# Half-size steps for VectorE, a last product in four column tiles, and moved look-ups in a one-core recommendation tower

## What was changed

VectorE's turns, comparisons (from block 0's rounds on) and reciprocals are each issued as two half-size instructions, one after the round before and one after the round that did the whole until now. The last product (256 to 1) is no longer one row of 512 columns, in blocks 0 to 2 two pieces of 256 columns; it is four tiles of 128 columns that write PSUM rows 0, 32, 64 and 96, and ScalarE copies 128x128 instead of 1x512. The wide look-up is done in blocks 0 and 1 instead of 0 and 2. VectorE makes 47 one-hot rows instead of 53 and ScalarE 69 instead of 63. MLP stages and id loads move by some rounds with this.

```diff
-WIDE_BLOCKS = (0, 2)
+WIDE_BLOCKS = (0, 1)
 ACT_MADE = {(0, WIDE_GROUP): (0, 2, 4, 6, 8), (1, 0): range(7), (1, 1): range(7), (1, 2): range(7),
-            (2, 0): range(5), (2, 1): range(6), (2, 2): range(6), (2, WIDE_GROUP): (0, 1, 2, 3, 4),
-            (3, 0): range(5), (3, 1): (0, 1, 2, 4), (3, 2): range(6)}
+            (1, WIDE_GROUP): (0, 1, 2, 3, 4), (2, 0): range(6), (2, 1): (0, 1, 2, 4), (2, 2): range(6),
+            (3, 0): range(6), (3, 1): range(8), (3, 2): range(8)}
...
-    {**spread_out(2, 0, 0, (2, 3, 2, 3, 2, 2, 3, 2, 3, 2)), **spread_out(2, 1, 12, (2,) * 12),
-     **spread_out(2, 2, 39, (2, 3, 2, 3, 2, 2, 3, 2, 3, 2))},
-    {**spread_out(2, WIDE_GROUP, 0, (4, 4, 4, 4, 4, 4, 3, 3)), **spread_out(3, 0, 8, (3,) * 8),
-     **spread_out(3, 1, 18, (3,) * 8), **spread_out(3, 2, 41, (3,) * 8)},
+    {**spread_out(1, WIDE_GROUP, 0, (4, 4, 4, 4, 4, 4, 3, 3)), **spread_out(2, 0, 8, (3,) * 8),
+     **spread_out(2, 1, 18, (3,) * 8), **spread_out(2, 2, 41, (3,) * 8)},
+    {**spread_out(3, 0, 0, (2, 3, 2, 3, 2, 2, 3, 2, 3, 2)), **spread_out(3, 1, 12, (2,) * 12),
+     **spread_out(3, 2, 39, (2, 3, 2, 3, 2, 2, 3, 2, 3, 2))},
...
-            def turn(b, g):
+            def turn(b, g, half):
 
                 dve.wait_ge(gathered[g - HOT_GROUPS], TURNS * 16 * sum((n, g) in GATHER_NO for n in range(b + 1)))
-                dve.transpose(window(b, g), x_rows[:, g - HOT_GROUPS, :, :].rearrange("p t e -> p (t e)")
-                              ).then_inc(cold_windows, 1)
+                turns = slice(half * TURNS // 2, (half + 1) * TURNS // 2)
+                turned = dve.transpose(window(b, g)[:, half * HALF:(half + 1) * HALF],
+                                       x_rows[:, g - HOT_GROUPS, turns, :].rearrange("p t e -> p (t e)"))
+                if half:
+                    turned.then_inc(cold_windows, 1)
+
+            def invert(b, half):
+                at = slice(half * LN // 2, (half + 1) * LN // 2)
+                dve.wait_ge(std_ready, b + 1)
+                inverted = dve.reciprocal(normed_sb[:, at], std_sb[:, at])
+                if half:
+                    inverted.then_inc(rstd_ready, 1)
...
+                    if i + 1 in TURNS_AFTER[b]:
+                        turn(*TURNS_AFTER[b][i + 1], 0)
                     if i in TURNS_AFTER[b]:
-                        turn(*TURNS_AFTER[b][i])
+                        turn(*TURNS_AFTER[b][i], 1)
                     for q, c in by_round(EQUALS[b]).get(i, ()):
-                        compare_ids(q, c)
+                        compare_ids(q, c, slice(GROUP // 2, GROUP))
+                    for q, c in by_round(EQUALS[b]).get(i + 1, ()):
+                        compare_ids(q, c, slice(0, GROUP // 2))
...
-            def last_product(b, at, first_part, last_part):
+            def last_product(b):
+
                 for c in range(M2):
                     pe.wait_ge(a2_ready, M2 * b + c + 1)
-                    if c == 0 and first_part:
+                    if c == 0:
                         take_misc(("out", b))
-                    last = pe.matmul(misc_ps[0:1, at], const("w3", c), a2[:, c, at], start=(c == 0), stop=(c == M2 - 1))
-                if last_part:
-                    last.then_inc(mlp_filled, 1)
+                    for q in range(QUADS):
+                        last = pe.matmul(misc_ps[QUAD * q:QUAD * q + 1, 0:LN], const("w3", c), a2[:, c, q * LN:(q + 1) * LN],
+                                         start=(c == 0), stop=(c == M2 - 1))
+                last.then_inc(mlp_filled, 1)
```

More of the change, by code:

```diff
@@ L145 @@
     by_act(1, 1, (19, 21, 22, 24, 25, 27, 28)) + by_act(1, 2, (30, 31, 33, 34, 36, 37, 39)) +
[L146 to L149, removed]
+    by_act(1, WIDE_GROUP, (41, 42, 44, 45, 47)),
+    by_act(2, 0, (1, 2, 4, 5, 7, 8)) + by_act(2, 1, (9, 11, 13, 18)) + by_act(2, 2, (30, 31, 33, 34, 36, 38)) +
+    at_rounds(3, 0, (43, 44, 45, 47), range(4)),
+    at_rounds(3, 0, (1, 3), (4, 5)) + by_act(3, 1, (4, 5, 7, 8, 12, 13, 14, 17)) +
+    by_act(3, 2, (28, 30, 31, 33, 34, 36, 38, 40)),
     []]
@@ L153 @@
     by_dve(1, 1, (27,)) + by_dve(1, 2, (39,)),
-    by_dve(2, 0, (0, 2, 4)) + by_dve(2, 1, (13, 18)) + by_dve(2, 2, (40, 43)),
-    by_dve(2, WIDE_GROUP, (0, 1, 2, 3, 4)) + by_dve(3, 0, (8, 9, 11)) + by_dve(3, 1, (13, 15, 18, 22)) +
-    by_dve(3, 2, (42, 44)),
+    by_dve(1, WIDE_GROUP, (1, 2, 3, 4, 5)) + by_dve(2, 0, (11, 12)) + by_dve(2, 1, (17, 19, 20, 21)) +
+    by_dve(2, 2, (43, 45)),
+    by_dve(3, 0, (4, 6)),
     []]
@@ L178 @@
      26: "middle_1_0_a", 27: "middle_1_1_a", 28: "middle_1_2_a", 29: "middle_1_3_a",
[1 row of a table removed]
-NORM_AFTER = [None, 14, 20, 7]
-IDS_AFTER = [{1: 5, 2: 6, 3: 7, 4: 8}, {1: 9, 3: 10, 4: 11}, {1: 12, 2: 13}, {}]
[1 row of a table added]
+NORM_AFTER = [None, 23, 14, 7]
+IDS_AFTER = [{1: 5, 2: 6, 3: 7, 4: 8}, {1: 9, 2: 10, 3: 11, 4: 12}, {1: 13}, {}]
 LATER_ROWS_AFTER = 8
@@ L301, in interaction_tower @@
         first_ids_h = startup[:, len(HOT) * P:len(HOT) * P + BS]
-        y_sb = h_sb[0:1, :]
+        y_sb = h_sb[:, 0:LN]
         def const(name, col=0):
@@ L607, in store_out @@
                 act.wait_ge(mlp_filled, mlp_count(b, "out"))
-                act.activation(y_sb, misc_ps[0:1, :], ACT.Copy).then_inc(y_ready, 1)
+                act.activation(y_sb, misc_ps[:, 0:LN], ACT.Copy).then_inc(y_ready, 1)
                 act.wait_ge(y_ready, b + 1)
-                act.dma_start(out[b * BS:(b + 1) * BS, :].rearrange("b o -> o b"), y_sb).then_inc(out_done, 16)
+                act.dma_start(out[b * BS:(b + 1) * BS, :].rearrange("(q n) o -> q (n o)", q=QUADS), y_sb[0:P:QUAD, :]
+                              ).then_inc(out_done, 16)
             def mlp(b, stage):
@@ L699, in split_low, with compare_ids @@
                 dve.tensor_tensor(table_part(k, 2), stage_rows(k), table_part(k, 1), ALU.subtract).then_inc(low_parts, 1)
-            def compare_ids(q, c):
+            def compare_ids(q, c, fields):
                 n = FIRST_CHUNK[q] + c
@@ L708, in compare_ids @@
                     dve.wait_ge(looked_up, n - CHUNKS + 1)
-                dve.tensor_scalar(one_hot[0:HOT_P, n % CHUNKS, :, :], hot_ids_h[0:HOT_P, q % 2, :, :],
-                                  chunk_rows(LOOKUPS[q][1], c, ""), None, ALU.is_equal).then_inc(dve_hot, 1)
+                made = dve.tensor_scalar(one_hot[0:HOT_P, n % CHUNKS, fields, :], hot_ids_h[0:HOT_P, q % 2, fields, :],
+                                         chunk_rows(LOOKUPS[q][1], c, ""), None, ALU.is_equal)
+                if fields.stop == GROUP:
+                    made.then_inc(dve_hot, 1)
             def multiply(b, i):
@@ L731, in multiply @@
                                       ).then_inc(multiplied, 1)
-            def turn(b, g):
+            def turn(b, g, half):
                 dve.wait_ge(gathered[g - HOT_GROUPS], TURNS * 16 * sum((n, g) in GATHER_NO for n in range(b + 1)))
-                dve.transpose(window(b, g), x_rows[:, g - HOT_GROUPS, :, :].rearrange("p t e -> p (t e)")
-                              ).then_inc(cold_windows, 1)
+                turns = slice(half * TURNS // 2, (half + 1) * TURNS // 2)
[9 more added lines that the diff above has]
+                    inverted.then_inc(rstd_ready, 1)
             def norm(b):
-                dve.wait_ge(std_ready, b + 1)
-                dve.reciprocal(normed_sb[:, :], std_sb[:, :]).then_inc(rstd_ready, 1)
                 dve.wait_ge(rstd_ready, b + 1)
@@ L752, in compare_first @@
                 for c in range(first, end):
-                    compare_ids(k, c)
+                    compare_ids(k, c, slice(0, GROUP))
             dve.wait_ge(vectors_in, 16)
@@ L768, in _ @@
             compare_first(2, 0, 4)
-            turn(0, HOT_GROUPS)
+            turn(0, HOT_GROUPS, 0)
+            turn(0, HOT_GROUPS, 1)
             compare_first(2, 4, CHUNKS)
@@ L773, in _ @@
                     multiply(b, i)
+                    if i + 1 == NORM_AFTER[b]:
+                        invert(b - 1, 0)
                     if i == NORM_AFTER[b]:
+                        invert(b - 1, 1)
+                    if b and i == NORM_AFTER[b] + 1:
                         norm(b - 1)
@@ L788, in _ @@
                         split_low(WIDE_GROUP)
+            invert(BLOCKS - 1, 0)
+            invert(BLOCKS - 1, 1)
             norm(BLOCKS - 1)
@@ L936, in mlp @@
                 elif stage == "out":
-                    last_product(b, at, first_part, last_part)
+                    last_product(b)
             def last_mlp():
@@ L960, in last_mlp @@
                         middle(b, m, c, t_ps[:, 2, m, :], slice(0, BS), True)
-                last_product(b, slice(0, BS), True, True)
+                last_product(b)
             spread_first_ids(0)
```

## The computation

```
e = stack([tbl_f[ids[:, f]] for f in range(40)], axis=1)      # 2048 x 40 x 32, tables of 1000 to 125000 rows
t = einsum('bpe,pef->bpf', e[:, i, :], W)                     # 780 pairs i < j, W 780 x 32 x 32
p = einsum('bpf,bpf->bp', t, e[:, j, :])
h = p @ dense_w + dense_b                                     # 2048 x 16
z = (h - mean(h)) * rsqrt(var(h) + 1e-3) * gamma + beta
h = relu(concat([z, dense_ctx], 1) @ W_top1 + b_top1)         # 32 -> 512
h = relu(h @ W_top2 + b_top2)                                 # 512 -> 256
y = h @ W_top3                                                # 256 -> 1
```

## Where the time went without the edit

| what | value |
|---|---|
| time, median of 3 | 591.86 us (591.74 to 591.90) |
| profiled execution | 591.92 us, span 590.1 us |
| TensorE busy | 570.7 us, 97% |
| VectorE busy | 532.2 us, 90% |
| ScalarE busy | 293.7 us, 50% |
| GpSimd busy | 400.7 us, 68% |
| granted TensorE clock | 1.00 |

### One profiled run, no edit

The page is one execution under the profiler, slowest core; times in us unless marked ns, Lnnn a source line. Parts: engine busy times, 40 slices in busy tenths (PEclk is TensorE's granted clock), DMA queues, the critical chain, the costliest instruction groups (busy, mean ns, idle before and its releaser), DMA issues.

```text
span 590.1 us, 11923 instructions
## 1 busy us (share of the span) xinstructions
PE 570.7 (97%) x5064; PEld 171.2 (29%) x5064; DVE 532.2 (90%) x504; ACT 293.7 (50%) x210; POOL 400.7 (68%) x421
## 2 busy tenths in 40 slices
PE   2989999999999999999999999999999999999997
PEld 0322323223223323222323333322232233232232
DVE  3999999999999999888999999888899999999972
ACT  4659499999967260566938944066401110000002
POOL 6777777777777777777777777777777777770000
DMA  5698303022322202201231220200302010200100
GB/s 133 185 231 231 80 19 82 18 50 51 84 50 50 50 14 46 54 14 36 54 89 46 62 50 14 50 14 14 86 15 49 14 49 14 50 15 1 37 1 1
DMA packets 31470, 32.57 MB, mean 55 GB/s; under 512 B 9501, under 2 KB 25325, under 8 KB 31417
## 3 DMA queue, kind: packets, MB, share of 16 engines
q1 hardware_dynamic: 17352, 24.37, 16.1%
q0 software_dynamic: 13312, 6.84, 6.8%
q10 hardware_dynamic: 752, 0.60, 0.5%
HBM read 21.21 MB, written 0.07 MB: 36 GB/s over the span
## 4 chain that ended last, share of the span: by engine, by line
PE 89%; DVE 7%; DMA 1%; ACT 1%; issue 1%; SPq 0%; DVEq 0%
PE t_ps L860 37%; PE h_ps L873 31%; PE misc_ps L844 12%; DVE products L730 5%; PE misc_ps L897 3%; PE misc_ps L925 1%; DMA products<-in_tbl 1%; PE t_ps L897 1%; PE misc_ps L907 1%; ACT one_hot L569 1%; DVE one_hot L709 1%; PE t_ps L844 0%; DVE hot_parts L699 0%; PE misc_ps L892 0%; DVE products L694 0%
## 5 line engine op out<-in xcount | busy, mean ns | idle before, releaser
L730 DVE TENSOR_TENSOR products<-t_ps,windows 128x1024 f32<-128x1024 f32 x400 | 466.2, 1216 | 32.2 <-PE t_ps L860 29.3
L532 POOL DMA_INDIRECT x_rows<-in_cold_rows,ids_sb x416 | 400.1, 962 | 126.8 <-issue 126.5
L860 PE MATMUL t_ps<-windows,w_sb 32*128 32x512 f32 x1600 | 263.8, 638 | 2.8 <-DVE products L730 2.8
L873 PE MATMUL h_ps<-products,dw_sb 128*16 128x512 f32 x1600 | 210.1, 597 | 0.4 <-DVE products L730 0.4
L569 ACT ACTIVATE one_hot<-hot_ids_h,vectors_sb 125x2048 bf16<-125x2048 f16 x63 | 125.3, 1989 | 6.8 <-PE misc_ps L844 6.7
L575 ACT ACTIVATE one_hot<-one_hot 125x2048 bf16<-125x2048 bf16 x63 | 120.3, 1909 | 1.7
L860 PEld LDWEIGHTS t_ps<-windows,w_sb 32*128 32x128 f32 x1600 | 86.8, 183 | 111.8 <-issue 54.6
L844 PE MATMUL misc_ps<-one_hot,hot_parts 125*32 125x512 bf16 x1056 | 76.2, 388 | 5.7 <-DVE hot_parts L699 4.6
L873 PEld LDWEIGHTS h_ps<-products,dw_sb 128*16 128x16 f32 x1600 | 26.2, 94 | 152.2 <-issue 84.8
L844 PEld LDWEIGHTS misc_ps<-one_hot,hot_parts 125*32 125x32 bf16 x1056 | 30.1, 99 | 74.0 <-issue 56.9
L584 ACT ACTIVATE windows<-misc_ps 128x512 f32<-128x512 f32 x13 | 7.7, 591 | 78.5 <-PE misc_ps L844 72.3
(11 more groups left out here) (49 smaller groups left out, 99.5 us busy)
## 6 DMA issues: line engine op xcount, KB each, us to landing
x_rows<-in_cold_rows,ids_sb POOLq DMA_INDIRECT x416
hot_ids_h<-hot_ids_dram SPq DMA_DIRECT2D x11, 512.0 KB
windows<-windows SPq DMA_DIRECT2D x40, 128.0 KB
windows<-windows SPq DMA_DIRECT2D x80, 64.0 KB
products<-in_tbl SPq DMA_DIRECT2D x12, 125.0 KB
w_sb<-in_w_rows SPq DMA_DIRECT2D x1, 896.0 KB
dw_sb<-in_dw SPq DMA_DIRECT2D x4, 216.0 KB, 4.8
w_sb<-in_w_rows SPq DMA_DIRECT2D x1, 832.0 KB, 8.1
```

The lines of the kernel that those rows point to most:

```text
L532: pool.indirect_dma_start(x_rows[:, g - HOT_GROUPS, t, :], None, cold_rows[:, :], bass.IndirectOffsetOnAxis(ap=rows_sb[:, b, g - HOT_GROUP ...
L730: dve.tensor_tensor(products[:, m % RING, :, :], t_ps[:, m % SLOTS, :, :], factor, ALU.mult).then_inc(multiplied, 1)
L860: last = pe.matmul(t_ps[:, m % SLOTS, at, :], w_sb[s * E:(s + 1) * E, i * P:(i + 1) * P], window(b, ROUNDS[i][s][0])[s * E:(s + 1) * E, :] ...
L873: last = pe.matmul(h_ps[QUAD * s:QUAD * s + D, :], dw_sb[:, GROUP * i + s, :], products[:, m % RING, in_slot(b, i, s // 2).index(s), :], s ...
```

## Timing with the edit

Run time went down by 0.68%.

| | before | after |
|---|---|---|
| time, median of 4 | 591.88 us | 587.74 us |
| ratio, 95% interval | | 0.9932 (0.9919 to 0.9944) |
| profiled execution / span | 591.92 / 590.1 us | 587.74 / 585.9 us |
| TensorE busy | 570.7 us | 568.2 us |
| VectorE busy | 532.2 us | 533.2 us |

What follows compares the result with a forecast made beforehand. The prediction took TensorE to set the pace in the middle blocks, VectorE only in block 3's rounds without look-ups. Terms 2.6 + 0.6 + 0.8 + 2 = 6.0 us less gave 585.9 us, range 582.5 to 589.5.

Steps and rivals of the forecast that it cites:

- The forecast terms of the product: Last product: 2.6 us less in blocks 1 and 2, about 0.6 in block 3, 0.8 at the end.
- What the product costs TensorE: Last product, per block: 2.1 us busy time before, 0.8 us as two centering-like products, so 1.3 us less.
- Work taken from TensorE counts nearly in full in two blocks and in part in the third: Blocks 1 to 3: TensorE paces the middle blocks; the product gives 2.6 us in blocks 1 and 2, 0.6 in block 3.
- The end of the kernel: After the last block: half the product can run before the second activation comes, an estimated 0.8 us less.
- Two half bursts in place of one whole, which three PSUM slots of slack were to hide better: All blocks: VectorE bursts of 0.70 to 0.78 us become two of half that, better hidden from TensorE; 2 us less.
- the price: VectorE: halving 25 turns, 23 comparisons and four reciprocals gives back 2 to 3 us of the 4.7 us saved.
- The moved look-up and the six rows for ScalarE: Blocks 1 and 2: wide look-up moves, TensorE's sum stays as it is, half-loaded ScalarE takes six rows; no gain counted.
- The feared stops for late rows: Block 1, four look-ups beside the MLP: late one-hot rows or id loads stop TensorE, giving 594 us; slower had chance 0.05.

Runs made afterwards that it cites:

- complete halves alone: Kernel before with turns, comparisons and reciprocals in halves a round apart, including round 0's first comparison halves in blocks 1 and 2, missing from an earlier run: 592.48 us, ratio 1.0007.

## Afterwards

### Why the prediction was right in direction and too large by half

Forecast were 6.0 us less, 585.9 us, in a range of 582.5 to 589.5. Measured were 4.1 us less, 587.74 us (ratio 0.9932, 0.9919 to 0.9944). The main cause of the gain is the last product in four column tiles: the kernel before with this part alone took 589.35 us, 2.9 us less (ratio 0.9951, 0.9938 to 0.9964). Neither of the other parts brings anything measurable alone: the halved steps 1.0007 (0.9998 to 1.0016), the moved look-ups with ScalarE's six more rows 0.9993 (0.9984 to 1.0002). The remaining 1.2 us came, as far as the runs can tell, only with all three together: product and halves without the new schedule (the moved look-ups, the six rows and the MLP stages and id loads that moved with them) stood at 0.9961 (0.9947 to 0.9975), product and new schedule with whole steps at 0.9944 (0.9930 to 0.9958). Only the first of these is clear of the whole change, and barely. The forecast terms of the product, 4.0 us in sum, brought 2.9, and the 2 us of the halves brought none alone; that the time still fell well into the range is in part luck, as these 1.2 us stood in no term.

**What the product costs TensorE** was forecast well: 2.1 us per block down to 0.8. Its busy time fell from 2.05 to 0.62 us. In the chain, which sets the time, it fell from 1.68 to 0.44: 1.24 us less where 1.3 were forecast. The two sides of that difference were each 0.4 us too high, one as a busy time of overlapping records and one as twice the time of a similar product, so the closeness is in part luck. The Trainium skill, "TensorE: Matmul & The Clock Gate", section "Part 3: Packing small matmuls — row/col tiling", says that products in different column groups of the array run in it at the same time. The trace agrees: 16 records of 128 columns stand for 0.44 us in the chain, where eight records of 256 columns stood for 1.68 us.

**"Work taken from TensorE counts nearly in full in two blocks and in part in the third"** is the step that failed. It judged whole blocks by the engine that is slower on average, and gave 1.3, 1.3 and 0.6 us to blocks 1 to 3. The product alone took 0.68, 0.79 and 1.00 us out of them, 2.5 of the 3.7 us that left the chain (4.3 by busy time), and the block that was to give least gave most. What counts is the round. Two rounds per block held a piece of the product and were 2.89 us of work for TensorE each. VectorE's two multiplications need about 2.27 us per round. TensorE can get ahead of that by its PSUM slots and no more, and then it waits. Now one round takes 2.49 and the emptied one 2.27 us: 1.0 us less for 1.24 us of TensorE's chain, and that is what block 3 gave. In block 1, with the product alone, TensorE went through the emptied round in 2.05 us, and then its interaction took 1.53 us instead of 1.07 in the round behind it, and 1.44 instead of 1.09 in the next, behind a turn: part of the saving had gone to waiting for VectorE, which had lost the idle time of the long rounds. Two runs settle it. With the product of these blocks left out altogether, 1.68 us less of the chain in each (2.0 by busy time), the kernel took 588.67 us, only 3.3 us less than before and not 5 or 6. With it done twice, 5.2 us more in all, it took 597.12 us, and everything added was paid.

**The end of the kernel**, forecast 0.8 us shorter, became 0.4 us shorter. Product and copy did what was expected, 0.9 us (the copy of 128x128 took 0.28 us, that of 1x512 0.59). The step left out the store: from four partitions instead of one it was issued in 0.51 us instead of 0.23, and the span ended 1.97 us after the copy instead of 1.54.

**Two half bursts in place of one whole, which three PSUM slots of slack were to hide better**, forecast 2 us, brought none alone. The mechanism exists: one whole turn in a stretch paced by TensorE made TensorE wait 0.40 us, and its halves twice 0.13. What was mis-sized is the price. Forecast were 2 to 3 us of VectorE's busy time for 52 instructions split in two. The complete halves alone cost 5.0 us for 59 of them (537.2 us busy against 532.2), and beside product and new schedule 5.5 us for 53 (533.2 against 527.7): about 0.1 us each. So VectorE's sum, which was to fall by about 2 us with the six comparisons gone, rose by 1.0. That this price, and not something else, ate up the gain is likely but was not isolated. The Trainium skill, "Perfetto Trace Analysis", section "Optimizing Scalar/DVE Operations", says that if these engines "aren't saturated, but are causing bubbles on other engines, breaking up instructions may allow work to be completed sooner", and also that larger operations can improve throughput if the engine is saturated. The runs agree with both: VectorE is near 90% busy, a third of the wait was saved at that turn, and there was no gain over the kernel.

**The moved look-up and the six rows for ScalarE** were given no gain of their own. Alone it has none (0.9993). Block 1 went from 136.71 to 140.43 us and block 2 from 140.19 to 133.43, which is one exchange of places and not a gain of 6.8 us. But with product and halves it is worth 1.7 us, which the sum, a plain addition of parts, could not hold. In single profiles, blocks 1 and 2 together lost 0.54 us by it alone, 0.80 beside the product, and 1.54 beside product and halves. It takes six comparisons from VectorE (3.8 us of busy time by itself, 528.4 against 532.2), whose spare time the other two parts use up: the product by shortening the rounds in which it idled, the halves by 5.0 us of work. This may be the reason, but it is not shown: ScalarE's six rows, the changed places and the moved MLP stages were not run apart, and beside the product with whole steps the schedule brought only 0.4 us, inside the noise. The feared stops for late rows did not come: in the kernel after, TensorE waited 0.5 us in all for one-hot rows of VectorE (1.1 before), and no wait for a row of ScalarE is listed.

### What to carry to other kernels

Where two engines take turns at setting the pace, price a saving round by round: over a few rounds the time is the larger of the two engines' times, and what lies under the other's floor is worth nothing, while what is added above it is paid in full. This is an upper bound: it gave 1.0 us per block, which block 3 reached, but blocks 1 and 2, where VectorE also has turns and comparisons to do, gave 0.7 and 0.8. Take the work of a pipelined engine from the chain and not from busy times, which here made the product 2.05 us instead of 1.68. Halving instructions of the second-busiest engine has a price per instruction that must be added up first, here about 0.1 us of busy time for each one split (the means alone say 0.16 to 0.22, as they leave out how consecutive instructions overlap). A tail is summed down to the end of its store, not to the last computation.

### What the runs showed of the hardware

A store of 2 KB from four partitions kept ScalarE's queue 0.51 us instead of 0.23 for one from a single partition, and the span ended 0.4 us later after the copy.

In some executions, of before and of after alike, the mean granted clock was 0.994 to 0.999 instead of 1.000. In the profile of after it fell once, in block 0 (stretch, length, busy time of TensorE, its weight loads, VectorE, ScalarE and GpSimd, granted clock, DMA share, GB/s):

```profile
36.00:41.00 5.00, 3.59 (x32) 1.08 (x20) 5.00 (x5) 4.21 (x3) 4.08 (x4) 1.00 0.86 281
41.50:44.90 3.40, 3.40 (x16) 0.57 (x16) 3.23 (x4) 3.40 (x3) 2.74 (x3) 0.50 1.08 233
45.00:50.00 5.00, 5.00 (x42) 1.51 (x40) 5.00 (x7) 4.97 (x4) 3.79 (x4) 1.00 1.02 303
```

For 3.4 us it stood at the lower of its two levels, 1.2 GHz, after a stretch in which TensorE was busy 3.59 of 5 us. In the profile of before TensorE was busy just as long in the same 5 us, and the clock stayed at 1.00. Block 0 ended at 173.1 to 173.4 us in the profiles with a mean clock of 1.000 (before, product alone, product + halves), at 173.3 to 174.0 in three with 0.997 and the drop in this place (after, schedule alone, product + schedule), at 172.88 in a fourth (product twice), and at 174.66 and 175.22 us in the two with 0.994 (halves complete, product left out). So the 0.63 us that block 0 gained from before to after may be the drop, though one drop of this length did not always show, and single profiles of this kernel are better compared from block 1 on.
